# A Mamba-2, gated MLP and hyper-connection block: where TensorE waits for weighted x and time steps, half an input group and a tanh moved

## The chip, the cores and the metric

One core of a Trainium2 chip runs the whole kernel; the other cores are idle. The metric is the device time of one execution in microseconds. All numbers ahead of the result come from three timed runs and one profiled execution of the kernel before the change.

## What is computed

The input is 2 x 1024 tokens of 512 features. Each of two sublayers is wrapped as x + layernorm(sublayer(layernorm(x))). The first sublayer is a Mamba-2 mixer followed by a gated MLP (1792 hidden features), the second mixes four streams of 128 features with matrices made doubly stochastic by 50 Sinkhorn steps. The change touches the Mamba mixer alone. Cut to what matters there:

```python
zxbcdt = rmsnorm(x) @ w_in.T                     # z 512, xs 128, B 128, C 512, dt 4
xBC = silu(causal_conv4(concat(xs, B, C)) + conv_b)
dt = softplus(dt + dt_bias)                      # time steps, 4 heads
cs = cumsum(dt * -exp(A_log))                    # in chunks of 128 tokens
Ldec = tril(exp(cs[q] - cs[k]))
Yd = ((C @ B.T) * Ldec) @ (x * dt)               # within the chunk
states = (exp(cs[-1] - cs) * B).T @ (x * dt)     # what the chunk adds to the state
S = exp(cs[-1]) * S + states                     # the state, from chunk to chunk
Yo = C @ S_before * exp(cs)                      # from the chunks before
y = (Yd + Yo + D * x) * silu(z);  h = res + y @ w_out.T
```

## The kernel before

The kernel has two phases, each an `nc.Block` with one hand-ordered program for each engine, and a barrier between them. All order within an engine is that of the code, and between engines semaphores are waited on by hand. Phase one (lines 308 to 1236) is the Mamba mixer, phase two (from line 1423) the MLP and the stream mixing. In phase two a small planner with costs and due times lays out the work of the streams between the MLP's products; the change doesn't touch it.

Phase one runs over NA = 8 tiles of 256 tokens, each of two chunks (c = 0, 1) of 128 tokens. The loop body of each engine, `body(m, q, ...)`, does the scan of tile m, the output projection of the chunk before and of chunk 0, and the input side of tile m + 1, interleaved. Bodies 0 to 6 have a next tile (`nxt`); the eighth (m = 7) has none and is written out apart, with the first products of the MLP in its gaps. Matrix products are split in high and low parts, three matmuls for one, which is why they come in threes.

TensorE's body (lines 1194 to 1217) is: `scan_in(m, 0)` (transposes, cumulative sums, scores; line 1110 is its first matmul), `u_transpose` of the next tile, `out_proj(m - 1, 1)` (line 1150), `dt_proj` (line 1089), input group 0 (`in_proj`, line 1077), `dt_transpose` (line 1097), `scan_out(m, 0)`, `h2_transpose(m - 1)`, group 1, `scan_in(m, 1)`, group 2, `out_proj(m, 0)`, group 3, `scan_out(m, 1)`, group 4. An input group is two halves of 12 matmuls, each half 128 output features in one half of a PSUM bank; the five groups take two banks in turn, so each waits until the group before the last was read out: groups 2 to 4 for `tap_ready`, which ScalarE signals at the end of `conv_in` (line 512), groups 0 and 1 for `zs_ready`. Group 0 also waits, ahead of its second half, for `dth_ready`: ScalarE has copied the projected time steps (`dt_copy`, line 526), which `dt_transpose` then reads.

`scan_out` (lines 1127 to 1141) first computes y in the bank `b_y` (line 1134: decayed scores times x; line 1136: state times decayed C), then the product for the new state in the bank `b_cs` (line 1140). The weighted x `xw` is read by line 1140 alone, but is waited for at the head, line 1128. The bank `b_y` is shared with the output projection, whose result VectorE must have added to the residual (`residual`, line 900, signal `h_ready`).

ScalarE's second half of a body (lines 653 to 669) is: copy of token-major x (line 544), exponentials (line 551), y_hi (line 580), `x_times_d`, `xbc_th(m + 1, 0)` (the tanh of the SiLU of x and B, line 536), `decays(m, 1)` (line 556, which waits for VectorE's `differences`, line 843), `conv_in(m + 1, 2)` (lines 508 and 512), `x_weighted(m, 1)` (line 563), `xbc_th(m + 1, 1)`, a square sum, `xbc_th(m + 1, 2)`, two tanhs of z (line 518). VectorE's second half (lines 1000 to 1028) is: the convolutions 0 and 1 (line 776) with the chain of small steps for dt (lines 799 to 832) between them, `xbc_silu(0)` (line 784), `differences`, `rms_out` (line 752), `decay_scores` (lines 852 and 857), `residual`, `xbc_silu(1)`, which waits for the second tanh, convolution 2, `state_update` (line 880, waits for line 1140), `xbc_silu(2)`, on which the next `scan_in` waits, y + Dx (line 868), the gate (line 873), the SiLU of z (line 790). GpSimd makes the low part of y (line 435) and the decayed C (line 430). The words "first state update" and "second state update" below mean those of chunk 0 and chunk 1.

Of the kernel before, what the change touches and what calls it, by code (L numbers as in the profile page):

```python
# [27 lines left out]
KD = D // P  # L28
# [6 lines left out]
CA = TA // P  # L35
# [60 lines left out]
def mamba_mlp_mhc(nc, x, w_in, w_dt, conv_w, conv_b, w_out, gate_w, up_w, down_w, ln_w,  # L96
# [9 lines left out]
    with ExitStack() as whole:  # L106
        def sem(name):
            return whole.enter_context(nc.semaphore(name))
# [67 lines left out]
        with ExitStack() as st:  # L176
# [86 lines left out]
            ip_done = sem("in_projection_pair_done")  # L263
# [9 lines left out]
            dth_ready = sem("dt_by_head_copied")  # L273
# [14 lines left out]
            xw_ready = sem("x_weighted_ready")  # L288
# [19 lines left out]
            with nc.Block() as block:  # L308
# [163 lines left out]
                def _(act):  # L472
# [49 lines left out]
                    def dt_copy(m):  # L522
                        act.wait_ge(dth_done, m + 1)
                        if not (isinstance(m, int) and m == 0):
                            act.wait_ge(dtp_done, m)
                        a.copy(dt_h[:, :], b_misc[0:H, 0:TA]).then_inc(dth_ready, 1)  # L526
# [5 lines left out]
                    def xbc_th(m, q, g):  # L532
                        act.wait_ge(conv_step, m * 3 * CONV + CONV * (g + 1))
                        if not (isinstance(m, int) and m == 0):
                            act.wait_ge(xbc_ready, m * 3 + g - 2)
                        a.activation(xbc_tanh[:, g, :], xbc[:, q, 2 * g:2 * g + 2, :].rearrange("p c q -> p (c q)"),
                                     ACT.Tanh).then_inc(xtanh, 1)

                    def tok_major(m, c):
                        act.wait_ge(misc_done, m * CA + c + 1)  # L540

                        if not (isinstance(m, int) and m * CA + c == 0):
                            act.wait_ge(st_done, m * CA + c)
                        a.copy(xb_tok[:, :], b_misc[:, 0:2 * P + H]).then_inc(xb_ready, 1)

                    def exp_cs(m, c):
                        act.wait_ge(csbc_done, m * CA + c + 1)
                        if not (isinstance(m, int) and m * CA + c == 0):
                            act.wait_ge(cd_ready, m * CA + c)
                            act.wait_ge(s_upd, m * CA + c)  # L550
                        a.activation(ecs[:, :], b_cs[:, :], ACT.Exp, scale=-1.0).then_inc(ecs_ready, 1)

                    def decays(m, c):

                        act.wait_ge(diff_done, m * CA + c + 1)
                        a.activation(decay[:, :], decay[:, :], ACT.Exp, scale=-1.0).then_inc(e_ready, 1)
# [19 lines left out]
                    def y_high(m, c):  # L576
                        act.wait_ge(yg_ready, m * CA + c + 1)
                        if not (isinstance(m, int) and m * CA + c == 0):
                            act.wait_ge(o_done, m * CA + c)
                        a.copy(y_hi[:, :], y[:, :]).then_inc(yh_ready, 1)  # L580
# [51 lines left out]
                    def body(m, q, before, nxt):  # L632
                        QOF[0] = 1 - q
                        if before:
                            y_high(m - 1, 1)
                        tok_major(m, 0)
                        exp_cs(m, 0)
                        x_times_d(m, q, 0)
                        if nxt:
                            u_high(m + 1)  # L640
                        decays(m, 0)
                        x_weighted(m, 0)
                        if before:
                            square_sum(m - 1, 1)
                        if nxt:
                            dt_copy(m + 1)
                            dt_e(m + 1)
                            conv_in(m + 1, 0)
                        if before:
                            h2t_copy(m - 1)  # L650
                        if nxt:
                            conv_in(m + 1, 1)
                        tok_major(m, 1)
                        exp_cs(m, 1)
                        y_high(m, 0)
                        x_times_d(m, q, 1)
                        if nxt:
                            xbc_th(m + 1, 1 - q, 0)
                        decays(m, 1)
                        if nxt:  # L660
                            conv_in(m + 1, 2)
                        x_weighted(m, 1)
                        if nxt:
                            xbc_th(m + 1, 1 - q, 1)
                        square_sum(m, 0)
                        if nxt:
                            xbc_th(m + 1, 1 - q, 2)
                            z_th(m + 1, 1 - q, 0)
                            z_th(m + 1, 1 - q, 1)
# [5 lines left out]
                    m = NA - 1  # L675
# [370 lines left out]
                def _(pe):  # L1046
# [12 lines left out]
                                                       u[:, t, (2 * i + k) * P:(2 * i + k + 1) * P], ident[:, :])  # L1059
                            ins.then_inc(ut_done, 1)  # L1060

                    def in_proj(m, q, g):

                        if g < 2:
                            if not (isinstance(m, int) and m == 0):
                                pe.wait_ge(zs_ready, m * 2 - 1 + g)
                        else:
                            pe.wait_ge(tap_ready, m * 3 + g - 1)
                        bank = b_ip[(q + g) % 2]
                        for c in range(2):  # L1070
                            if g == 0 and c == 1 and not (isinstance(m, int) and m == 0):
                                pe.wait_ge(dth_ready, m + 1)
                            col = (2 * g + c) * P
                            n = 0
                            for k in range(KD):
                                for wv, uv in ((win_hi, u_hi), (win_lo, u_hi), (win_hi, u_lo)):
                                    ins = t_.matmul(bank[:, c * TA:c * TA + TA], wv[:, k, col:col + P], uv[:, k, :],  # L1077
                                                    start=(n == 0), stop=(n == 3 * KD - 1))
                                    n += 1
                        ins.then_inc(ip_done, 1)  # L1080

                    def dt_proj(m):
                        pe.wait_ge(ul_ready, m * 2 + 2)
# [41 lines left out]
                                  start=True, stop=True).then_inc(g_done, 1)  # L1125

                    def scan_out(m, c):
                        pe.wait_ge(xw_ready, m * CA + c + 1)
                        pe.wait_ge(m_ready, m * CA + c + 1)
                        pe.wait_ge(cd_ready, m * CA + c + 1)  # L1130
                        if not (isinstance(m, int) and m * CA + c == 0):
                            pe.wait_ge(h_ready, m * CA + c)
                            pe.wait_ge(s_upd, m * CA + c)
                        t_.matmul(b_y[:, :], xb_tok[:, 0:P], decay[:, :], start=True, stop=False)
                        for hh in range(H):
                            ins = t_.matmul(b_y[:, hh * P:hh * P + P], state[:, hh * P:hh * P + P],
                                            c_dec[:, hh * P:hh * P + P], start=False, stop=(hh == H - 1))
                        ins.then_inc(y_done, 1)

                        t_.matmul(b_cs[:, :], xb_tok[:, P:2 * P], xw[:, :], start=True, stop=True)\  # L1140
                            .then_inc(st_done, 1)

# [51 lines left out]
                    def body(m, q, before, nxt):  # L1194
                        scan_in(m, q, 0, nxt)
                        if nxt:
                            u_transpose(m + 1)
                        if before:
                            out_proj(m - 1, 1)
                        if nxt:  # L1200
                            dt_proj(m + 1)
                            in_proj(m + 1, 1 - q, 0)
                            dt_transpose(m + 1)
                        scan_out(m, 0)
                        if before:
                            h2_transpose(m - 1)
                        if nxt:
                            in_proj(m + 1, 1 - q, 1)
                        scan_in(m, q, 1, nxt)
                        if nxt:  # L1210
                            in_proj(m + 1, 1 - q, 2)
                        out_proj(m, 0)
                        if nxt:
                            in_proj(m + 1, 1 - q, 3)
                        scan_out(m, 1)
                        if nxt:
                            in_proj(m + 1, 1 - q, 4)

                    body(0, 0, False, True)
                    with pe.Fori(0, NA // 2 - 1) as b:  # L1220
# [2 lines left out]
                    m = NA - 1  # L1223
# [1009 lines left out]
```

## Time and profile before

| what | value |
|---|---|
| timed runs | 982.09, 982.30, 982.78 us; median 982.3 |
| profiled execution, its own time | 981.21 us |
| its span, first to last instruction | 979.5 us |
| mean granted TensorE clock | 0.926 of full speed |
| TensorE matmuls busy | 792.7 us (81%), 5408 instructions |
| VectorE busy | 805.1 us (82%) |
| ScalarE busy | 430.8 us (44%) |
| GpSimd busy | 134.7 us (14%) |

The profile's times are in us from the span's start. A matmul's busy time is modelled to the end of its pipeline, so neighbours overlap: the spacing of two starts tells the rate. In a row, the part in brackets is the idle time of the engine just before, and what it was put down to. "PE" is TensorE, "PEld" its weight loads, "DVE" VectorE, "ACT" ScalarE, "POOL" GpSimd, "SPq" the issues of the DMA queue of SyncE. Lines are those of the kernel before. Phase one ends and phase two begins at 336 us.

### The profile page before, as it was taken

What the parts mean: (1) busy time and instruction counts of PE and PEld (TensorE: products, weight loads), DVE (VectorE), ACT (ScalarE), POOL (GpSimd) and SP (SyncE); (2) the same over time, 40 slices, a digit from 0 to 9 for tenths busy, and PEclk for the clock granted to TensorE, in tenths of its full rate; (3) what the DMA queues carried; (4) which work ended last, traced back from release to release, by engine and by line L of the source; (5) the groups of instructions that cost most, each with busy time, mean ns of one, the idle gap of its engine ahead of it and who ended that gap; (6) DMA issues with size and microseconds to landing.
All of it is one profiled execution on the core that took longest, in us unless ns stands there. A gap on an engine that the chain in (4) does not pass through costs nothing.

```text
span 979.5 us, 18051 instructions
## 1 busy us (share of the span) xinstructions
PE 792.7 (81%) x5408; PEld 708.2 (72%) x5408; DVE 805.1 (82%) x3851; ACT 430.8 (44%) x1116; POOL 134.7 (14%) x283
## 2 busy tenths in 40 slices
PE   4799999999997888999999999999999999530000
PEld 4678788788775877999998899898899998420000
DVE  6888888798786365479898898898898988989986
ACT  6445555555565443231325413624514624425232
POOL 2123213212121000100002001101110110201010
PEclk9899999999999999999999999999999999855555
DMA  8001011011024344522223322242232232000000
GB/s 336 31 23 65 9 58 64 21 43 43 22 80 178 110 137 146 183 62 80 78 64 97 97 66 98 65 120 75 65 132 55 64 118 57 33 1 22 1 22 22
DMA packets 34149, 74.57 MB, mean 76 GB/s; under 512 B 4112, under 2 KB 6800, under 8 KB 33552
## 3 DMA queue, kind: packets, MB, share of 16 engines
q1 hardware_dynamic: 34064, 73.58, 23.2%
q8 instruction: 36, 0.59, 0.3%
q14 instruction: 49, 0.40, 0.1%
HBM read 57.31 MB, written 16.25 MB: 75 GB/s over the span
## 4 chain that ended last, share of the span: by engine, by line
PE 28%; DVE 23%; ACT 6%; issue 4%; DMA 3%; POOL 1%; SPq 0%; DVEq 0%; ACTq 0%; POOLq 0%
PE bank L170 17%; PE bank L2124 8%; DVE colv L1647 3%; DVE colv L1650 3%; DVE pm L1653 2%; DVE pm L1643 2%; DVE rowv L1640 2%; ACT prod L2042 2%; DVE rowv L1637 2%; DMA down_lo_scr<-dn_lo 2%; PE bank L2143 2%; DVE th L1463 1%; DVE g_lo L1471 1%; DVE mix L1761 1%; PE bank L2133 1%
## 5 line engine op out<-in xcount | busy, mean ns | idle before, releaser
L170 PE MATMUL bank<-h_hi,up_hi 128*128 128x256 f32 x448 | 128.5, 287 | 3.9 <-DVE up_lo L1431 3.9
L170 PE MATMUL bank<-h_hi,gate_hi 128*128 128x256 f32 x448 | 127.9, 285 | 0.7 <-PEq L308 0.7
L170 PE MATMUL bank<-h_lo,up_hi 128*128 128x256 f32 x448 | 126.6, 283 | 0.0
L170 PE MATMUL bank<-h_hi,up_lo 128*128 128x256 f32 x448 | 126.6, 283 | 0.0
L170 PE MATMUL bank<-h_hi,gate_lo 128*128 128x256 f32 x448 | 125.7, 281 | 0.0
L170 PE MATMUL bank<-h_lo,gate_hi 128*128 128x256 f32 x448 | 125.1, 279 | 0.0
L1995 ACT CAST g_hi<-th 128x256 fp32r<-128x256 f32 x100 | 40.5, 405 | 142.1 <-DVE th L1463 139.6
L1077 PE MATMUL bank<-u_hi,win_hi 128*128 128x256 f32 x320 | 98.6, 308 | 4.4 <-ACT dt_h L526 3.0
L1988 ACT ACTIVATE th<-bank 128x256 f32<-128x256 f32 x100 | 38.4, 384 | 135.8 <-PE bank L170 135.6
L2124 PE MATMUL bank<-dn_hi,g_hi 128*128 128x512 f32 x224 | 90.6, 404 | 2.5 <-DVE g_lo L1471 2.5
L1077 PE MATMUL bank<-u_hi,win_lo 128*128 128x256 f32 x320 | 91.3, 285 | 0.0
L1077 PE MATMUL bank<-u_lo,win_hi 128*128 128x256 f32 x320 | 91.3, 285 | 0.0
L170 PEld LDWEIGHTS bank<-h_hi,up_hi 128*128 128x128 f32 x448 | 85.4, 191 | 7.4 <-DVE up_lo L1431 7.2
L2042 ACT ACTIVATE prod<-xs,pm 128x128 f32<-128x128 f32 x240 | 75.6, 390 | 31.2 <-DVE pm L1657 26.8
L170 PEld LDWEIGHTS bank<-h_hi,gate_hi 128*128 128x128 f32 x448 | 84.7, 189 | 5.9 <-ACT th_early L610 0.9
L2124 PE MATMUL bank<-dn_lo,g_hi 128*128 128x512 f32 x224 | 88.4, 395 | 0.0
L2124 PE MATMUL bank<-dn_hi,g_lo 128*128 128x512 f32 x224 | 87.8, 392 | 0.0
L170 PEld LDWEIGHTS bank<-h_hi,gate_lo 128*128 128x128 f32 x448 | 84.5, 189 | 4.3 <-issue 0.5
L170 PEld LDWEIGHTS bank<-h_lo,up_hi 128*128 128x128 f32 x448 | 85.6, 191 | 0.0
L170 PEld LDWEIGHTS bank<-h_hi,up_lo 128*128 128x128 f32 x448 | 85.4, 191 | 0.1
L170 PEld LDWEIGHTS bank<-h_lo,gate_hi 128*128 128x128 f32 x448 | 84.5, 189 | 0.0
L1647 DVE TENSOR_REDUCE colv<-pm 128x8 f32<-128x32 f32 x400 | 75.0, 200 | 1.6
(221 smaller groups left out, 2116.2 us busy)
## 6 DMA issues: line engine op xcount, KB each, us to landing
dn_lo<-down_lo_scr SPq DMA_DIRECT2D x98, 256.0 KB, 2.6
x_t<-in_x SPq DMA_DIRECT2D x8, 512.0 KB, 4.2
h_scr<-h SPq DMA_DIRECT2D x8, 512.0 KB, 2.6
h2t_scr<-h2t SPq DMA_DIRECT2D x8, 512.0 KB, 2.9
h_first<-h2t_scr SPq DMA_DIRECT2D x8, 512.0 KB, 3.6
hm<-h_scr SPq DMA_DIRECT2D x8, 512.0 KB, 4.0
xs<-in_x SPq DMA_DIRECT2D x8, 512.0 KB, 4.6
out<-mix SPq DMA_DIRECT2D x16, 256.0 KB, 2.7
```

Of the source, the lines that this page charges most:

```text
L170: ins = t_.matmul(out, wv[:, j, k * P:k * P + P], hv[:, m % 2, k, :], start=(n == 0), stop=(n == 3 * KD - 1))
L1077: ins = t_.matmul(bank[:, c * TA:c * TA + TA], wv[:, k, col:col + P], uv[:, k, :], start=(n == 0), stop=(n == 3 * KD - 1))
L1637: s.done(v.tensor_reduce(row, by_row(p4), AX.X, ALU.add))
L1640: s.done(v.reciprocal(row, row))
L1643: s.done(v.scalar_tensor_tensor(by_row(p4), row_b(u), SCALE_UP, by_row(p4), ALU.mult, ALU.mult))
L1647: s.done(v.tensor_reduce(col_v(u), by_col(p4), AX.X, ALU.add))
L1650: s.done(v.reciprocal(col, col))
L1653: s.done(v.scalar_tensor_tensor(flat_i(p4), col_b(u), 1.0 if k == SINK - 1 else SCALE_UP, flat_i(p4), ALU.mult, ALU.mult))
L1988: a.activation(th_of(i), b_gate[i % 2][:, 0:TA], ACT.Silu).then_inc(th_ready, 1)
L1995: a.copy(g_hi[:, q, :], th_of(i)).then_inc(gh_ready, 1)
L2042: ins = a.activation(prod[:, k % 2, ii * P:ii * P + P], xs[:, b % XS, n * P:n * P + P], ACT.Copy, scale=block_mixer(b, ii, n))
L2124: ins = t_.matmul(b_down[t][:, :], gv[:, q, t * P:t * P + P], wv, start=(j == 0 and n == 0), stop=(j == NJ - 1 and n == 2))
```

## The change

Four edits, all in phase one. On ScalarE, the tanh `xbc_th(m + 1, 1)` goes from behind `x_weighted(m, 1)` to ahead of `decays(m, 1)`. On TensorE, in `scan_out` the wait for the weighted x goes from the head to just before the product that reads it; in input group 0 the wait for the copied time steps goes from ahead of the second half to ahead of the last three of its twelve matmuls; and input group 4 is cut in two: its first half, with the group's wait for `tap_ready`, is issued before `scan_out(m, 1)`, its second half behind it, and the second half gives the signal `ip_done`.

```diff
@@ -656,12 +656,12 @@
                         x_times_d(m, q, 1)
                         if nxt:
                             xbc_th(m + 1, 1 - q, 0)
+                        if nxt:
+                            xbc_th(m + 1, 1 - q, 1)
                         decays(m, 1)
                         if nxt:
                             conv_in(m + 1, 2)
                         x_weighted(m, 1)
-                        if nxt:
-                            xbc_th(m + 1, 1 - q, 1)
                         square_sum(m, 0)
                         if nxt:
                             xbc_th(m + 1, 1 - q, 2)
@@ -1059,25 +1059,28 @@
                                                        u[:, t, (2 * i + k) * P:(2 * i + k + 1) * P], ident[:, :])
                             ins.then_inc(ut_done, 1)
 
-                    def in_proj(m, q, g):
-
-                        if g < 2:
+                    def in_proj(m, q, g, half=None):
+
+                        if half == 1:
+                            pass
+                        elif g < 2:
                             if not (isinstance(m, int) and m == 0):
                                 pe.wait_ge(zs_ready, m * 2 - 1 + g)
                         else:
                             pe.wait_ge(tap_ready, m * 3 + g - 1)
                         bank = b_ip[(q + g) % 2]
-                        for c in range(2):
-                            if g == 0 and c == 1 and not (isinstance(m, int) and m == 0):
-                                pe.wait_ge(dth_ready, m + 1)
+                        for c in range(2) if half is None else (half,):
                             col = (2 * g + c) * P
                             n = 0
                             for k in range(KD):
+                                if g == 0 and c == 1 and k == KD - 1 and not (isinstance(m, int) and m == 0):
+                                    pe.wait_ge(dth_ready, m + 1)
                                 for wv, uv in ((win_hi, u_hi), (win_lo, u_hi), (win_hi, u_lo)):
                                     ins = t_.matmul(bank[:, c * TA:c * TA + TA], wv[:, k, col:col + P], uv[:, k, :],
                                                     start=(n == 0), stop=(n == 3 * KD - 1))
                                     n += 1
-                        ins.then_inc(ip_done, 1)
+                        if half != 0:
+                            ins.then_inc(ip_done, 1)
 
                     def dt_proj(m):
                         pe.wait_ge(ul_ready, m * 2 + 2)
@@ -1125,7 +1128,6 @@
                                   start=True, stop=True).then_inc(g_done, 1)
 
                     def scan_out(m, c):
-                        pe.wait_ge(xw_ready, m * CA + c + 1)
                         pe.wait_ge(m_ready, m * CA + c + 1)
                         pe.wait_ge(cd_ready, m * CA + c + 1)
                         if not (isinstance(m, int) and m * CA + c == 0):
@@ -1137,6 +1139,7 @@
                                             c_dec[:, hh * P:hh * P + P], start=False, stop=(hh == H - 1))
                         ins.then_inc(y_done, 1)
 
+                        pe.wait_ge(xw_ready, m * CA + c + 1)
                         t_.matmul(b_cs[:, :], xb_tok[:, P:2 * P], xw[:, :], start=True, stop=True)\
                             .then_inc(st_done, 1)
 
@@ -1212,9 +1215,10 @@
                         out_proj(m, 0)
                         if nxt:
                             in_proj(m + 1, 1 - q, 3)
+                            in_proj(m + 1, 1 - q, 4, 0)
                         scan_out(m, 1)
                         if nxt:
-                            in_proj(m + 1, 1 - q, 4)
+                            in_proj(m + 1, 1 - q, 4, 1)
 
                     body(0, 0, False, True)
                     with pe.Fori(0, NA // 2 - 1) as b:
```

## Rows read from the trace of the kernel before

**Rows 1.** Busy time by stage: engines in us, TensorE clock, DMA share, GB/s.

```profile
49.00:300.00 251.00, 234.05 (x1551) 196.65 (x1550) 209.39 (x596) 140.90 (x350) 61.01 (x89) 1.00 0.14 52
312.00:316.00 4.00, 4.00 (x13) 2.73 (x13) 0.00 (x0) 0.39 (x2) 0.00 (x0) 0.57 0.00 0
316.00:325.00 9.00, 9.00 (x65) 8.28 (x64) 5.02 (x11) 3.60 (x8) 1.29 (x1) 1.00 0.01 2
```

**Rows 2.** Waits of TensorE, 0 to 480 us: sum, times, longest.

```profile
PE bank L1134 <- ACT xw L563: 9.8, 7, 2.1
PE bank L1077 <- ACT dt_h L526: 3.0, 5, 0.6
```

**Rows 3.** Timeline of TensorE, body m = 2, up to the time steps: start, us, instruction.

```profile
112.82 0.50 PE L1150 MATMUL bank<-wout_hi,y_hi 128*128 128x512 f32 x1
...
118.43 0.28 PE L1077 MATMUL bank<-u_lo,win_hi 128*128 128x256 f32 x1
119.29 0.39 PE L1077 MATMUL bank<-u_hi,win_hi 128*128 128x256 f32 x1 [0.58 <-ACT dt_h L526]
119.51 0.28 PE L1077 MATMUL bank<-u_hi,win_lo 128*128 128x256 f32 x1
```

**Rows 4.** Timelines of ScalarE and of the weight loads (PEld), same place.

```profile
118.89 0.34 ACT L526 COPY dt_h<-bank 4x256 f32<-4x256 f32 x1
...
119.28 0.19 PEld L1077 LDWEIGHTS bank<-u_hi,win_hi 128*128 128x128 f32 x1 [0.78 <-ACT dt_h L526]
```

**Rows 5.** Timeline of VectorE, body m = 2, from first to second state update.

```profile
124.04 1.12 DVE L880 SCALAR_TENSOR_TENSOR state<-state,ecs,bank 128x128 f32<-128x128 f32 x4 [2.44 <-PE bank L1140]
...
135.33 1.12 DVE L843 SCALAR_TENSOR_TENSOR decay<-bank,xb_tok,mask 128x128 f32<-128x128 f32 x4
...
138.59 0.68 DVE L900 TENSOR_TENSOR h<-bank,h 128x512 f32<-128x512 f32 x1
140.22 0.69 DVE L784 SCALAR_TENSOR_TENSOR xbc<-xbc_tanh,xbc 128x512 f32<-128x512 f32 x1 [0.96 <-ACT xbc_tanh L536]
...
143.21 1.12 DVE L880 SCALAR_TENSOR_TENSOR state<-state,ecs,bank 128x128 f32<-128x128 f32 x4
144.24 0.68 DVE L784 SCALAR_TENSOR_TENSOR xbc<-xbc_tanh,xbc 128x512 f32<-128x512 f32 x1
```

**Rows 6.** Timeline of TensorE, body m = 2, around both scan outputs.

```profile
122.98 1.02 PE L1140 MATMUL bank<-xw,xb_tok 128*128 128x512 f32 x2
...
138.15 0.28 PE L1077 MATMUL bank<-u_lo,win_hi 128*128 128x256 f32 x1
139.72 1.13 PE L1134 MATMUL bank<-decay,xb_tok 128*128 128x512 f32 x2 [1.29 <-ACT xw L563]
...
141.58 1.02 PE L1140 MATMUL bank<-xw,xb_tok 128*128 128x512 f32 x2
142.04 0.68 PE L1077 MATMUL bank<-u_hi,win_hi 128*128 128x256 f32 x1
...
145.31 0.27 PE L1110 MATMUL bank<-ident,xbc 128*128 128x128 f32 x1
```

**Rows 7.** Timeline of ScalarE, body m = 2, second half.

```profile
136.49 0.64 ACT L556 ACTIVATE decay<-decay 128x512 f32<-128x512 f32 x1 [4.23 <-DVE decay L843]
...
137.49 1.02 ACT L512 ACTIVATE xbc<-bank,convb_sb,convw_sb 128x256 f32<-128x256 f32 x2
138.40 1.27 ACT L563 ACTIVATE xw<-xb_tok,wk 128x128 f32<-128x128 f32 x4
```

**Rows 8.** Timelines of VectorE and GpSimd, where body m = 2 begins.

```profile
108.74 0.68 DVE L784 SCALAR_TENSOR_TENSOR xbc<-xbc_tanh,xbc 128x512 f32<-128x512 f32 x1
...
111.49 1.28 POOL L435 TENSOR_TENSOR y_lo<-y,y_hi 128x512 fp32r<-128x512 f32 x1 [3.93 <-ACT y_hi L580]
```

**Rows 9.** Timeline of VectorE, one step of the time-step chain.

```profile
130.73 1.29 DVE L821 SCALAR_TENSOR_TENSOR acc<-acc,s 128x8 f32<-128x8 f32 x1
```

**Rows 10.** Timeline of the DMA queue of SyncE, where the second phase begins.

```profile
336.00 1.29 SPq L1848 DMA_DIRECT2D dn_raw<-in_down_w  x3
```

## The prediction

> **What bounds the kernel now.** I read the busy time by stage first. In the Mamba loop (49 to 300 us) TensorE is busy 234 of 251 us at full clock, VectorE 209, ScalarE 141 [rows 1]. So TensorE sets the pace there, with some 2 us of idle time in a body of some 36 us. The table of waits then says for what it waits: seven times for the weighted x (ScalarE, line 563), ahead of the scan's output at line 1134, 9.8 us in sum, and five times for the copied time steps (line 526), inside the first input group, 3.0 us in sum [rows 2]. The change aims at these two. An idle sum is not yet a gain, though: the reader should ask at each of the two places what would be late next. For that I read the timelines of one body, m = 2, in the order of its work. The other bodies repeat its pattern.
>
> **Part 1: the wait for the time steps moves 9 matmuls down.** The first half of the first group ends with a matmul at 118.43; its successors follow each other by 0.12 us, so the second half would begin at 118.55. It begins at 119.29, and after this restart the second matmul comes 0.22 later, at 119.51, where without a stall it would stand at 118.67 [rows 3]. The stall thus costs 0.84 us, more than its 0.58 of idle time, since the row counts the draining pipeline as busy. The copy ends at 118.89 + 0.34 = 119.23, and the weight load held by the wait starts at 119.28 [rows 4], 0.05 later. After the change the wait stands at the tenth matmul of the half, whose weight load would come at 118.43 + 9 x 0.12 = 119.51 by the spacing of loads (0.12 after the last free one, then nine more). That is 0.2 us after the semaphore, so the stall goes entirely. Does the copy itself move? It stands behind VectorE's residual and a square sum on ScalarE, and those hang on the start of the body, as does the matmul stream (below), so the distance holds. Matmuls after it (transposes of the time steps, the first scan output, the next group) find their inputs ready, and VectorE sat idle 2.44 us until the state product came at 124.04 [rows 5]: it gets all 0.84 too. From there it works without a gap until its residual at 138.59, and ScalarE's convolution inputs and GpSimd's products follow TensorE's groups, so everything to the end of the body comes 0.84 earlier. What a wait that is already met costs is not shown apart: at least nothing, at most the 0.10 of a restart (0.22 - 0.12). I take nothing, as groups with such waits follow each other at the usual spacing. Five bodies (m = 1 to 5) have the stall: **5 x 0.84 = 4.2 us**, with 5 x 0.74 = 3.7 as the lower bound. Bodies 0 and 6 don't have it.
>
> **Part 2: weighted x is waited for later, half a group comes before the output, a tanh moves.** These act on one place and go together. Times in this part are those of before, without the shift of part 1.
> - TensorE finishes group 3 with a matmul at 138.15, so it is free at 138.27; the output starts at 139.72 [rows 6]. The weighted x ends at 138.40 + 1.27 = 139.67 [rows 7]. Without that wait the output still needs the residual, since it overwrites its bank, and that ends at 138.59 + 0.68 = 139.27 [rows 5]. The gap of 1.45 is now filled by half a group, 12 matmuls.
> - But the half group has a wait of its own, inherited from the whole group: the bank must be read out by the third convolution input, which ends at 137.49 + 1.02 = 138.51 [rows 7], 0.24 after TensorE is free. With 0.05 for the semaphore it starts at 138.56. A restart and 12 matmuls take 0.01 + 0.22 + 11 x 0.12 = 1.55. So the output starts at 140.11, **0.39 later** than before. The wait isn't gone, it is a shorter one (0.29) for another copy.
> - The state product follows the output by 1.86 (139.72 to 141.58), the weighted x is ready long before: 141.97. VectorE's state update follows the product by 1.06 (122.98 to 124.04) [rows 5, 6]: 143.03, against 143.21 before. So the whole block gives VectorE only 0.18.
> - Can VectorE use it? Before, it waited 0.96 for the second tanh, which stood behind the weighted x on ScalarE, then did the last convolution, and reached the update at 143.21 [rows 5]. ScalarE was idle 4.23 before the decays at 136.49 [rows 7], and the convolution that the tanh needs is over before the differences at 135.33 [rows 5]; the tanh (0.6) fits into that hole with the decays behind it unharmed. So the 0.96 goes, VectorE would be ready at 142.25, and it waits 0.78 for the state product instead. Here the tanh is what makes the gain possible: with the old one the update would stay at 143.21.
> - Who needs the update? Behind it comes the last SiLU product (144.24, so now 144.06), on which TensorE waits for the next body. TensorE starts its group 0.46 after the state product and needs 3.27 for 24 matmuls (142.04 to 145.31), so 12 x 0.12 less for the 12 that are left, and gets there at 141.97 + 0.46 + 1.83 = 144.26. The product ends at 144.06 + 0.68 = 144.74, so TensorE waits about 0.5 for VectorE. That wait is the new face of the old ones. From the SiLU product to the next output projection it is a chain over VectorE, ScalarE and GpSimd, 108.74 to 112.82, whose last link is the 1.28 at 111.49 [rows 3, 8]. It moves with the product.
>
> All seven bodies with a next tile have this: **7 x 0.18 = 1.3 us**. The bounds of one body: if the output slips by the length of one more matmul (0.28), the update comes 0.10 later than before; above, VectorE's 0.96. I stay near the low side, at the value that the rows give.
>
> **The rest.** No instruction is added or removed, and no DMA. The last tile's body has no next group, and there the output waits for the residual. The second phase starts at a barrier, where its first loads are issued together, at 336.00 [rows 10], so it is shifted as a whole, with 643 us behind it. Sum: 4.2 + 1.3 = 5.5 us. The profiled execution took 981.2 us (span 979.5, 1.7 around it), so 975.7 for it; the median of the runs is 1.1 higher, 982.3: **976.8 us**.
>
> One more thing could go with the shift: two steps of the time-step chain take 1.29 us at 130.73 and about as much behind it [rows 9], while GpSimd works, far more than the steps around them. Both sides move by the same 0.84, and body 0, which has no stall in its first group, shows the same pair, so I cost it at nothing.
>
> **Rivals.** (A measurement of this kernel can tell a change of 0.2%, 2.0 us, from none.)
> - *Only the time steps gain* (0.14): if the signal of the copy comes late or ScalarE's second half slips, the output is so late that VectorE wins nothing: 982.3 - 4.2 = 978.1.
> - *Both stalls go in full* (0.06): the half group isn't held by its bank, and VectorE's 0.96 is the limit: 982.3 - 4.2 - 7 x 0.96 = 971.4. Against it stands the end of the convolution input [rows 7].
> - *The time-step stall stays* (0.08): the slack at the moved wait is only 0.2 us [rows 3, 4], and if the body starts 0.8 earlier for TensorE than for ScalarE it is eaten: 982.3 - 1.3 = 981.0. Against it: the output projection, from which the stream runs, hangs on the same chain as ScalarE.
> - *Slower, by the clock* (0.04): after the last tile's wait for its residual the granted clock is 0.57 (between the levels of 2.4 and 1.2 GHz) for 4 us, then 1.00 again over 9.00 us of full work [rows 1]. If the shifted stretch lets these 9 us run at half clock, it costs 9.0: 982.3 - 5.5 + 9.0 = 985.8. It decides from 5.5 us of work on that drops to half clock, 7.5 for a slowdown that can be measured. Against it: waits of up to 2.1 us in the loop leave the clock at 1.00, and the stalls get shorter. The Trainium skill (TensorE: Matmul & The Clock Gate, Part 1) says that the monitor's window runs freely and isn't reset by the kernel, so by that rule the place of the fall may change with a shift, either way; no run so far shows it at another place.
> - *Nothing happens* (0.02), both waits replaced one for one: 982.3.
>
> **How the numbers follow.** The forecast has 0.66. Its own bounds: 3.7 from the time steps and -0.7 from the output (7 x -0.1) give 979.3; 4.2 and 7 x 0.45, half of VectorE's 0.96, give 975.0. With "only the time steps" inside, 974.9 to 979.4 leaves out 0.20. Faster: 0.66 + 0.14 + 0.06 = 0.86. Same: 0.08 + 0.02 = 0.10. Slower: 0.04.
>
> **What would show it.** Right: no wait of line 1077 for line 526; the wait of line 1134 for line 563 gone; a new one of line 1077 for line 512, some 0.2 to 0.3, seven times; TensorE at line 1110 waiting about 0.5 for line 784; VectorE without a wait for line 536 and with 0.7 to 0.8 at line 880 for line 1140; bodies 1 to 5 shorter by 1.0 each, 0 and 6 by 0.2; the second phase as long as before. Wrong: a wait for line 526 at the last three matmuls (part 1), an output that starts without a wait for line 512 (part 2), another length from the barrier on, or a different stretch of low clock between 300 and 336 us.

## The result, and the profile after

Five timed runs of the changed kernel gave 972.11 to 976.02 us, median 973.66; five of the kernel before, 978.75 to 982.78, median 982.09. The ratio is 0.9924 (95% interval 0.9905 to 0.9942), 7.5 us faster. The forecast was 976.8 with a range of 974.9 to 979.4: right in sign, too small. A second set, on another occasion (`e_whole` below), gave 0.9925 (0.9907 to 0.9943).

The profiled execution shows less: 976.0 us, a span of 974.3 against 979.5. So there are two questions: did the loop do what the steps say, and where is the rest. First the waits of TensorE from 0 to 480 us (sum, times, longest), which answer to [rows 2]. Lines moved by up to 4: 1077 is now 1079, 1134 is 1136, 1140 is 1143, 1150 is 1153, 1110 is 1113.

```profile
PE bank L1113 <- DVE xbc L784: 10.1, 8, 4.8
PE bank L1136 <- DVE h L900: 4.7, 2, 3.4
```

The waits for line 526 and for line 563 are gone. In their place line 1113, the head of the next body, waits for the SiLU product of line 784: seven times, 5.3 us in all (10.1 less the 4.8 of the start). The two waits for line 900 are those of the last tile, as before. The body m = 2 on TensorE, to set beside [rows 3, 6]:

```profile
109.07 0.30 PE L1113 MATMUL bank<-ident,xbc 128*128 128x128 f32 x1 [1.06 <-DVE xbc L784]
...
112.35 0.50 PE L1153 MATMUL bank<-wout_hi,y_hi 128*128 128x512 f32 x1
...
119.56 0.28 PE L1100 MATMUL bank<-ident,dt_h 4*128 4x4 f32 x2
...
138.76 1.02 PE L1136 MATMUL bank<-decay,xb_tok 128*128 128x512 f32 x2
139.62 1.05 PE L1138 MATMUL bank<-c_dec,state 128*128 128x128 f32 x8
140.51 1.02 PE L1143 MATMUL bank<-xw,xb_tok 128*128 128x512 f32 x2
```

Neither output has an idle time in front. The half group ahead of the second does, on the weight loads, and ScalarE shows why (its row and the load's):

```profile
136.14 1.02 ACT L512 ACTIVATE xbc<-bank,convb_sb,convw_sb 128x256 f32<-128x256 f32 x2
```

```profile
137.22 0.19 PEld L1079 LDWEIGHTS bank<-u_hi,win_hi 128*128 128x128 f32 x1 [0.35 <-ACT xbc L512]
```

And VectorE in the same body, to set beside [rows 5]:

```profile
122.69 1.12 DVE L880 SCALAR_TENSOR_TENSOR state<-state,ecs,bank 128x128 f32<-128x128 f32 x4 [1.88 <-PE bank L1143]
...
137.23 0.68 DVE L900 TENSOR_TENSOR h<-bank,h 128x512 f32<-128x512 f32 x1
137.83 0.68 DVE L784 SCALAR_TENSOR_TENSOR xbc<-xbc_tanh,xbc 128x512 f32<-128x512 f32 x1
138.43 2.46 DVE L776 SCALAR_TENSOR_TENSOR xbc<-xraw,convw_sb,xbc 128x256 f32<-128x256 f32 x6
141.57 1.12 DVE L880 SCALAR_TENSOR_TENSOR state<-state,ecs,bank 128x128 f32<-128x128 f32 x4 [0.69 <-PE bank L1143]
142.61 0.69 DVE L784 SCALAR_TENSOR_TENSOR xbc<-xbc_tanh,xbc 128x512 f32<-128x512 f32 x1
```

The wait for the tanh (0.96) is gone, and 0.69 of waiting for the state product stands in its place. From the output projection to the first update it is now 122.69 - 112.35 = 10.34, before 124.04 - 112.82 = 11.22: 0.88 less. From the first update to the second, 18.88 against 19.17: 0.29 less.

To compare whole kernels I cut each profile at three kinds of row: the last SiLU product (line 784) of body 0, that of body 6, and the first transfer of the second phase. **Loop** is the six bodies between the first two, **handover** the last tile up to the second phase. For the kernel before, the loop is 286.64 - 72.56 = 214.08 and the handover 336.00 - 286.64 = 49.36. "Start" is the time of the first SiLU product of all.

| kernel | start | loop | handover | second phase | span |
|---|---|---|---|---|---|
| before | 35.60 | 214.08 | 49.36 | 643.5 | 979.5 |
| changed | 36.34 | 208.07 | 49.38 | 643.6 | 974.3 |

The loop is 6.0 us shorter, and the start happened to be 0.7 longer. The second phase is shifted as a whole.

### The profile page after: what moved, and what is told of

Read it like the earlier page. It is cut to its first block, busy times and chain, and to the rows that moved or that the text cites. A ratio compares the mean times of both kernels' runs of the same rounds, so it can differ in the third digit from the quotient of the medians.

```text
span 974.3 us, 18051 instructions
## 1 busy us (share of the span) xinstructions
PE 793.4 (81%) x5408; PEld 708.7 (73%) x5408; DVE 804.7 (83%) x3851; ACT 432.0 (44%) x1116; POOL 134.9 (14%) x283
## 4 chain that ended last, share of the span: by engine, by line
PE 28%; DVE 23%; ACT 5%; issue 4%; DMA 3%; POOL 1%; SPq 0%; DVEq 0%; ACTq 0%; POOLq 0%
PE bank L170 17%; PE bank L2128 8%; DVE colv L1651 3%; DVE colv L1654 3%; DVE pm L1657 3%; DVE pm L1647 2%; DVE rowv L1644 2%; DVE rowv L1641 2%; ACT prod L2046 2%; DMA down_lo_scr<-dn_lo 2%; PE bank L2147 2%; DMA dn_raw<-in_down_w 1%; DVE th L1467 1%; DVE g_lo L1475 1%; DVE mix L1765 1%
```

## Experiments

All times are medians, of 4 to 12 runs unless said otherwise, beside the kernel before on the same chip. The stage table of all profiles stands at the end of this section; the sizes in the loop agree from profile to profile within 0.2 us, while whole runs of one kernel differ by up to 6 us, so I read small effects in the loop. Between the start and the loop lies body 0 (36.0 to 37.2 us), which isn't in the table.

**e_whole**: the changed kernel again.

> The changed kernel once more, in five rounds on one chip beside the kernel before. Theory A (the recorded one, with the sizes of the trace after): five bodies gain 1.1 us, the seventh 0.3, so 5.8 to 6.4 us, ratio 0.9935 to 0.9941; the larger difference of the first result is a difference of level between sets of runs, which showed 979 and 982 us for the same kernel before. Theory B: the change really gains 7.5 us or more (ratio 0.992 or less), and the surplus is outside the loop: then the span from the barrier to the end, or the start up to the first SiLU product, is shorter than before by 1.5 us in the profile.

973.36 us against 981.52, ratio 0.9925 (0.9907 to 0.9943): some 7.4 us once more, and this profile's span is 9.0 shorter. But the loop gives only 6.16 of it, the second phase 0.4, and the rest is start (0.5), body 0 (0.5) and handover (1.3). Theory A has the loop right, theory B the surplus, and the interval excludes neither.

The granted clock on record beside each run, a mean over the whole execution, parts the runs of both kernels. Three of the changed kernel's six have 0.928 (971.69 to 972.21 us), three 0.926 (974.52 to 975.55); of the kernel before two of eleven have 0.928 (978.88 and 978.91), nine 0.926 (980.59 to 982.46). Means of like against like differ by 6.9 and 6.6 us. What the ratio shows beyond that comes from the unequal mix, three of six against two of eleven. The clock of the handover, below, is one part of what sets the two apart.

**e_no_half**: group 4 in one piece behind the output, all else as changed.

```diff
                             in_proj(m + 1, 1 - q, 3)
-                            in_proj(m + 1, 1 - q, 4, 0)
                         scan_out(m, 1)
                         if nxt:
-                            in_proj(m + 1, 1 - q, 4, 1)
+                            in_proj(m + 1, 1 - q, 4)
```

> The whole change, but group 4 stays in one piece behind the second scan output. Theory A1 (the half group is what fills the gap, so it carries the gain of the block): without it the output waits for the residual instead, TensorE idles again for about 1.1 us, and the gain shrinks to that of the time steps, some 4.5 us. Theory A2 (the half group delays the output by 0.39 and with it VectorE's update, which the tanh alone would bring 0.96 earlier): without it the update is limited by VectorE itself at 0.96 earlier, TensorE becomes the limit of every second body, bodies gain 0.4 and 0.9 in turn instead of 0.2 to 0.3, and the kernel is 2 to 2.5 us faster than the changed one.

The loop is 206.14, 1.8 us shorter than with the half group (207.92). The bodies alternate between 35.0 and 33.8 instead of 35.0 and 34.3, so the half group costs 0.5 to 0.6 in every second body and next to nothing in the others. A2 holds in its direction, under its 2 to 2.5 us: cutting the group costs. On TensorE the output now waits, and comes earlier all the same. The rows are of TensorE and of VectorE in this kernel:

```profile
136.41 1.10 PE L1136 MATMUL bank<-decay,xb_tok 128*128 128x512 f32 x2 [1.09 <-DVE h L900]
```

```profile
135.47 0.68 DVE L900 TENSOR_TENSOR h<-bank,h 128x512 f32<-128x512 f32 x1
136.07 0.68 DVE L784 SCALAR_TENSOR_TENSOR xbc<-xbc_tanh,xbc 128x512 f32<-128x512 f32 x1
139.30 1.12 DVE L880 SCALAR_TENSOR_TENSOR state<-state,ecs,bank 128x128 f32<-128x128 f32 x4 [0.17 <-PE bank L1143]
```

From the residual to the second update it is 3.83, in the changed kernel 141.57 - 137.23 = 4.34. The time of this experiment alone, 973.12 (968.93 to 975.09) against 973.36, shows no gain: the profiled run has a handover of 51.0 us, and four of its six runs a granted clock of 0.924.

**e_no_tanh**: the tanh back behind the weighted x, all else as changed (the diff is the first hunk of the change, reversed).

> The whole change with the tanh at its old place. Theory A: VectorE waits 0.96 for it again and comes to the second update when it did before, while the state product is already there; the block gains nothing, the kernel is 1.3 to 2.0 us slower than the changed one (7 x 0.18 to 0.3), and the wait of line 880 for the state product in chunk 1 (0.69) is gone. Rival: the tanh is hidden, since the state product is what VectorE waits for anyway: no difference over 0.5 us.

The loop is 209.81, 1.9 longer; 974.62 us. VectorE waits again, and the wait for the state product in this chunk is gone:

```profile
139.19 0.69 DVE L784 SCALAR_TENSOR_TENSOR xbc<-xbc_tanh,xbc 128x512 f32<-128x512 f32 x1 [0.97 <-ACT xbc_tanh L536]
142.18 1.12 DVE L880 SCALAR_TENSOR_TENSOR state<-state,ecs,bank 128x128 f32<-128x128 f32 x4
```

**e_xw_head**: the wait for the weighted x at the head of the output again.

```diff
                     def scan_out(m, c):
+                        pe.wait_ge(xw_ready, m * CA + c + 1)
                         pe.wait_ge(m_ready, m * CA + c + 1)
...
-                        pe.wait_ge(xw_ready, m * CA + c + 1)
                         t_.matmul(b_cs[:, :], xb_tok[:, P:2 * P], xw[:, :], start=True, stop=True)\
```

> The whole change with the wait for weighted x back at the head of the scan output. Theory A: the weighted x is ready 0.4 us before the output starts behind its half group, so nothing changes, less than 0.5 us. Rival (moving this wait is what removed the 9.8 us of waits): seven waits of line 1136 for line 563 come back and the kernel is 1.5 us or more slower than the changed one.

974.48 us, ratio 0.9929. The loop is 208.17, and no wait for line 563 comes back. With the half group in front, this edit of the change does nothing.

**e_dt**: the kernel before with the moved wait for the time steps alone.

```diff
-                            if g == 0 and c == 1 and not (isinstance(m, int) and m == 0):
-                                pe.wait_ge(dth_ready, m + 1)
                             col = (2 * g + c) * P
                             n = 0
                             for k in range(KD):
+                                if g == 0 and c == 1 and k == KD - 1 and not (isinstance(m, int) and m == 0):
+                                    pe.wait_ge(dth_ready, m + 1)
```

> The kernel before with one edit, the wait for the time steps 9 matmuls later. Theory A: bodies 1 to 5 are 0.84 us shorter each, from SiLU product to SiLU product; the seven waits for weighted x stay. 4.2 us. Rival (something behind takes the gain back): under 2 us.

976.65 us against 981.54, ratio 0.9957 (0.9941 to 0.9972). The loop is 209.72, 4.4 shorter; each of bodies 1 to 5 has 0.86 to 0.89, body 6 nothing.

**e_tanh**: the kernel before with the tanh moved alone.

> The kernel before with one edit, the tanh ahead of the decays. Theory A2: VectorE comes to its second update up to 0.96 earlier and is held by the state product at 0.57 earlier; in every second body TensorE is the limit and takes none or little of it, so about 0.5 in three bodies and in the last, 1.5 to 2.5 us in all. Rival (VectorE has slack there, since TensorE sets the pace): no gain, under 0.5 us.

977.71 us, ratio 0.9965 (0.9953 to 0.9977). The loop is 211.48, 2.6 shorter: the tanh by itself gives more than the whole block of which it is a part. VectorE in body m = 2 of this kernel:

```profile
136.55 0.68 DVE L900 TENSOR_TENSOR h<-bank,h 128x512 f32<-128x512 f32 x1
137.15 0.69 DVE L784 SCALAR_TENSOR_TENSOR xbc<-xbc_tanh,xbc 128x512 f32<-128x512 f32 x1
140.61 1.12 DVE L880 SCALAR_TENSOR_TENSOR state<-state,ecs,bank 128x128 f32<-128x128 f32 x4 [0.40 <-PE bank L1140]
```

From the residual to the update it is 4.06, before 143.21 - 138.59 = 4.62: 0.56 less, where 0.57 was expected. In all it is just over the 2.5 that I had put, and the bodies with TensorE as their limit gained some 0.3 (the others 0.6), where none or little was expected. TensorE's waits for the weighted x, meanwhile, are all still there:

```profile
PE bank L1134 <- ACT xw L563: 9.8, 7, 2.1
```

This also prices the moved wait where no half group stands in front of it. `e_no_half` is the time steps, the tanh and the moved wait, and its loop is 7.9 shorter than that of the kernel before. Less 4.4 (`e_dt`) and 2.6 (this run), some 1.0 us is left for the moved wait; from the residual to the update it is 3.83 there against 4.06 here. That is a subtraction of runs; none has the tanh and the moved wait alone.

**e_out**: the whole change with the wait for the time steps where it was.

> The kernel before with the edits around the scan output alone (half group, wait for weighted x, tanh), the wait for the time steps where it was. Theory A: 0.2 to 0.3 us in each of seven bodies, 1.3 to 2.0 us, no more than the tanh alone gives. Rival (the block removes the 9.8 us of waits): 5 us or more.

979.91 us, ratio 0.9987 (0.9976 to 0.9998). The loop is 212.31, 1.8 shorter, 0.28 to 0.31 in each body. With the 4.4 of `e_dt` that makes 6.1, what the whole has: the two parts add. And it is 0.8 less than the tanh alone gives.

**v_res**: the changed kernel, and in the last tile's body VectorE does the residual first.

```diff
+                        residual(m, q, 0)
                         if last:
                             gate_low(4, 7)
-                        residual(m, q, 0)
```

> The changed kernel with one edit in the last body: VectorE does the residual of chunk 0 ahead of three pieces of low gate weights. It tests the clock of the handover. Clock theory: the spread of the runs (4 us) and the surplus over my forecast come from how often the granted clock falls to 1.2 GHz between the last loop body and the barrier, which hangs on the idle time ahead of the last scan output (3.4 us). With the residual earlier this idle time falls to 1 us or less and there is no fall there: the handover takes 43 to 46 us instead of 46 to 51, and the spread of the runs shrinks to under 2.5 us. Rival: the spread comes from elsewhere (loads, the second phase), and stays.

971.22 us (969.10 to 971.58). The handover is 45.6, the spread 2.5: just within what was expected, but a fall of the clock is left later on, ahead of the last transposes (0.64 in the 4 us that begin 40 us after the last SiLU product). To see the falls, take for each kernel the 8 us that begin 23 us after the last SiLU product, and 8 us that begin 41 us after it (between them lie 10 us at full clock). The columns are TensorE, its weight loads, VectorE, ScalarE and GpSimd in us, the granted clock (1.00 is the level of 2.4 GHz, 0.50 that of 1.2), the DMA share and GB/s. The kernel before, first profile:

```profile
309.64:317.64 8.00, 5.75 (x24) 4.28 (x25) 3.06 (x8) 1.82 (x5) 0.00 (x0) 0.79 0.00 0
317.64:327.64 10.00, 9.90 (x74) 9.22 (x72) 4.92 (x8) 4.73 (x12) 2.18 (x3) 1.00 0.01 2
327.64:335.64 8.00, 5.27 (x32) 5.07 (x32) 2.69 (x5) 4.22 (x10) 0.00 (x0) 0.79 0.32 131
```

The kernel before, `b_again1`:

```profile
308.87:316.87 8.00, 5.75 (x24) 4.27 (x25) 3.06 (x8) 1.83 (x5) 0.00 (x0) 0.79 0.00 0
316.87:326.87 10.00, 9.90 (x74) 9.21 (x72) 4.92 (x8) 4.73 (x12) 2.18 (x3) 1.00 0.01 2
326.87:334.87 8.00, 4.87 (x40) 4.70 (x41) 3.04 (x6) 4.82 (x11) 0.00 (x0) 1.00 0.34 132
```

And `e_no_tanh`:

```profile
306.05:314.05 8.00, 5.75 (x39) 4.82 (x40) 4.68 (x10) 2.27 (x7) 0.00 (x0) 1.00 0.00 0
...
324.05:332.05 8.00, 6.52 (x54) 6.35 (x55) 2.58 (x5) 4.06 (x10) 0.00 (x0) 1.00 0.51 190
```

The first has two falls (0.79 twice) and a handover of 49.36, the second one (47.98), the third none, with 39 matmuls in the same stretch, and 46.36. All of them have the same idle time of 3.38 us ahead of the last output. The output's row in `e_whole` and in `e_no_tanh`:

```profile
304.69 2.05 PE L1136 MATMUL bank<-decay,xb_tok 128*128 128x512 f32 x2 [3.38 <-DVE h L900]
```

```profile
308.31 1.10 PE L1136 MATMUL bank<-decay,xb_tok 128*128 128x512 f32 x2 [3.38 <-DVE h L900]
```

The same pair of matmuls takes 2.05 or 1.10 us, by where the fall comes.

**b_again1 and b_again2**: the kernel before, one profiled execution each.

> The kernel before, unchanged, profiled once more. Clock theory: loop and second phase are as long as in the first profile within 0.1 and 0.7 us; whatever differs is in the start and in the handover, by whole falls of the granted clock, and matches the difference of the two times.

> The same once more, for the same question: how often the clock falls in the handover of the kernel before. Clock theory: two falls (49.4 us) in most executions, one in the fast ones (48).

978.94 us with a handover of 47.98 and a start of 34.98; 981.48 us with 49.62 and 35.86. Loops of 214.10 and 214.08, second phases of 643.35 and 643.05. As expected.

**v_res_no_half**: the edits of `v_res` and `e_no_half` together.

> The changed kernel with the residual of the last body earlier and with group 4 in one piece. If both effects are what the profiles say, they add: the loop is 1.8 us shorter than with the half group, so 969 to 970 us. Rival (the half group pays in something the profile of one execution does not show): no better than the 971.2 with the half group.

967.96 us (967.02 to 968.54), ratio 0.9877 (0.9861 to 0.9894), better than expected. The loop is 206.17 as in `e_no_half`, and this profile has no fall in the handover, which is 44.3.

**v_order**: that, and in the loop the residual ahead of the decayed scores.

```diff
+                        if not last:
+                            residual(m, q, 0)
+                        decay_scores(m, q, 1)
                         if nxt2:
                             rms_out(m + 2, q)
-                        decay_scores(m, q, 1)
-                        residual(m, q, 0)
                         if last:
+                            residual(m, q, 0)
                             gate_low(4, 7)
```

> The one before, and in the loop VectorE does the residual of chunk 0 ahead of the decayed scores, and the normalised input of the tile after next behind them. In the profile without the half group, TensorE still waits 1.1 us a body for this residual ahead of the second scan output. Theory: the decayed scores bind next, 0.6 us earlier, so 0.6 in seven bodies: another 3 to 4 us, 965 to 967 us. Rival: the scores wait for ScalarE's decays anyway and the residual is then in nobody's way but the output comes no earlier: no gain.

967.10 us (965.60 to 967.81), ratio 0.9869 (0.9853 to 0.9886). The loop is 203.76, another 2.4 shorter and less than expected, since TensorE is nearly full there: in the 208 us before the last SiLU product it is busy 205.6, and what it waits for are the decayed scores (0.17 to 0.18 a body, 1.0 us in the six) and the SiLU product (0.9). The gain in the time is not separated from `v_res_no_half` by the intervals (this profile has a fall in the handover, 45.8 us, the other none); by the loop it is the best version here. By the ratio it takes 12.8 us less than the kernel before.

**b_res, v_res_again, a_again1, a_again2**: what was still open. The first is the kernel before with the edit of `v_res`, the second `v_res` itself beside it, the others the changed kernel, one profiled execution each.

> The kernel before with the one edit of the last body that v_res has (residual ahead of three pieces of low gate weights). Clock theory: its handover is as short as that of v_res, and v_res_again is faster than it by what the loop gives, 6.0 to 6.5 us. Rival (something of the change gains a further 1 us outside the loop): the two differ by 7.3 us or more, as without the edit.

> The changed kernel with the same edit, once more, to stand beside b_res on the same chip. Clock theory: 6.0 to 6.5 us less than b_res. Rival: 7.3 us or more less.

> The changed kernel, profiled once more. Clock theory: its time is start + loop + handover + 643.3 + 1.7, with the loop bodies as in the other profiles within 0.1 each and a handover of about 48.0 (one fall) or 49.4 (two falls).

> The same once more: which of the two handovers it meets. Clock theory as for the one before.

`b_res` 977.37 us (976.92 to 978.16), `v_res_again` 971.27 (970.44 to 972.61): 6.1 us apart, and loops of 214.08 and 207.96, 6.1 apart. Handovers of 45.5 and 45.4. So where the long idle stretch of the handover is out of both kernels, the change is worth what its loop is worth. The clock isn't full throughout there: each of the two has one later fall, at the same place. The 8 us that begin 36 us after the last SiLU product, in `b_res` and in `v_res_again`:

```profile
322.02:330.02 8.00, 5.50 (x35) 5.30 (x34) 2.69 (x5) 3.98 (x9) 0.61 (x1) 0.79 0.28 114
```

```profile
315.69:323.69 8.00, 5.50 (x36) 5.30 (x35) 2.69 (x5) 3.99 (x9) 0.57 (x1) 0.79 0.28 115
```

The two further executions of the changed kernel took 975.96 us with a handover of 49.38 and 973.06 with 48.01.

| profile | start | loop | handover | second phase |
|---|---|---|---|---|
| before | 35.60 | 214.08 | 49.36 | 643.5 |
| b_again1 | 34.98 | 214.10 | 47.98 | 643.4 |
| b_again2 | 35.86 | 214.08 | 49.62 | 643.1 |
| changed | 36.34 | 208.07 | 49.38 | 643.6 |
| e_whole | 35.09 | 207.92 | 48.02 | 643.1 |
| a_again1 | 35.71 | 208.05 | 49.38 | 644.2 |
| a_again2 | 35.35 | 208.04 | 48.01 | 643.2 |
| e_dt | 35.41 | 209.72 | 46.35 | 643.8 |
| e_tanh | 34.83 | 211.48 | 48.70 | 644.0 |
| e_out | 36.31 | 212.31 | 47.90 | 643.6 |
| e_no_tanh | 36.11 | 209.81 | 46.36 | 643.1 |
| e_xw_head | 35.94 | 208.17 | 49.32 | 643.2 |
| e_no_half | 35.37 | 206.14 | 51.03 | 643.3 |
| b_res | 35.18 | 214.08 | 45.53 | 643.9 |
| v_res | 35.63 | 208.02 | 45.58 | 643.9 |
| v_res_again | 35.12 | 207.96 | 45.37 | 643.7 |
| v_res_no_half | 35.42 | 206.17 | 44.29 | 643.3 |
| v_order | 35.24 | 203.76 | 45.82 | 643.0 |

## Why the prediction was too small

- **Time steps: right, size 0.87 for 0.84.** Five bodies, as forecast; `e_dt` shows 4.4 us where the sum has 4.2. No wait for line 526 is left in the changed kernel, so the slack of 0.2 was enough.
- **The output block: the right chain, its term too small, 0.29 for 0.18.** The new wait for line 512 is there (held load at 137.22, 0.06 after the copy's end), the output starts 1.54 after it (1.55 forecast), the update follows the product by 1.06. The sub-step that failed is the distance from output to state product: I took 1.86 from a row where the output came after a stall; directly behind the matmuls of an input group it is 140.51 - 138.76 = 1.75. These 0.11 in seven bodies are 0.8 us.
- **The tanh makes the gain possible: right**, and more than I said. Without it (`e_no_tanh`) the block's 1.8 is gone entirely (1.9). I had bounded the block by the residual and the bank, and hadn't asked whether each of its edits is worth having; `e_no_half` shows that the half group takes 1.8 away again, and `e_xw_head` that the moved wait does nothing behind it. The 9.8 us of waits in [rows 2] were, for the most part, not the change's to gain.
- **The next limit: right.** TensorE waits at the next body's head, 5.3 us in seven, 0.76 each; I had said 0.5, having left out the reset of the state, which lengthens it in every second body (1.06 at 109.07). The two long steps of the time-step chain are there as before (1.29 and 1.25 us in this body), costed rightly at nothing.
- **The step that put the time outside the range was "so it is shifted as a whole", on a base of three runs.** It holds for the second phase, not for the handover before it, nor for the start. The loop gained some 6.1 in six bodies and, with 0.3 for body 0 by the same rows, some 6.4 in seven, which from 982.3 is 975.9 and inside the range; the ratio says 7.4 to 7.5. The three runs of before that I was shown lay at 982.1 to 982.8, by their times all at the level of a handover with two falls of the clock; over all sets this kernel ran from 978.7 to 982.8. The changed kernel has two such levels too. In the first result the median of before (982.09) is a run of the upper one, that of the changed kernel (973.66, clock 0.928) a run of the lower one; its two runs with 0.926, 975.28 and 976.02, lie within the range, 6.7 below the mean of the three of before. So the surplus over the loop is, for the most part, a median that changed its level: luck, not a gain. With the long idle stretch out of both kernels (`b_res`, `v_res_again`) the difference is 6.1.
- **The clock rival: right place, wrong side.** My rival for the clock had the right place and only the wrong side: it should have stood in the range on both sides. By profile, one fall fewer is worth 1.4 us. The start goes with it: in the four profiles of the two kernels with two falls it is 35.6 to 36.3, in the three with one 35.0 to 35.4. The Trainium skill (TensorE: Matmul & The Clock Gate, Part 1) says that the monitor's window runs freely; the profiles agree, in that the stretch 41 us after the last SiLU product has a fall in the first profile of the kernel before (0.79) and none in `b_again1` (1.00).
- What stays open: whether the changed kernel meets the shorter handover more often than the one before. By the clocks on record it is 7 of its 13 runs (0.927 and 0.928) against 20 of 55 (0.928), too few to tell. That it depends on where the idle stretch lies after the loop was only argued, and why the start goes with the handover no run here shows.

## What to carry to other kernels

Bound each edit of a block by itself before believing the block: here one of four (the tanh) freed the engine that sets the end, one (the half group) filled TensorE's idle time and yet delayed the product that the next body hangs on, and one (the moved wait for the weighted x) did nothing behind the half group and gives, by subtraction, some 1.0 us without it. The waits that the table put first, 9.8 us for the weighted x, all stayed when the tanh moved, and the loop was 2.6 us shorter all the same. Filling an idle engine is worth something only if what stands behind the filling isn't on the chain. And where the granted clock falls in one execution of a kernel and not in the next, take several profiles of it, cut them into stages, and compare stages: the loops agreed to 0.2 us here, the whole runs to 4 or 6. Where a run has only its time and its mean granted clock, set runs of like clock side by side.

## What the runs showed of the hardware

Twelve of the profiles have a TensorE idle time of 3.4 us ahead of the last output. In ten the granted clock falls within the 8 us behind it, in two (`e_dt` and `e_no_tanh`), whose program text there is the same, it does not. Where that idle time is 2.4 us (`e_tanh`) or 1.0 (the five with the residual first) it doesn't fall there. Behind the wait of 4.8 to 5.0 us ahead of body 0's first transpose it falls in all eighteen (0.50 to 0.59 from 38 to 42 us). A fall in the handover costs 1.4 to 1.6 us here, and most handovers come in such steps (46.4, 48.0, 49.4, 51.0, where the first idle stretch is 3.4 us long; 48.7 and 49.6 fit less well).

The output takes 1.75 us up to the state product when it follows an input group without a pause, 1.83 to 1.86 after a stall or behind the small transposes (136.41 to 138.24 in `e_no_half`, [rows 6]); why, no run here shows.
